# A looped, in-place bitonic sort on VectorE and a looped ScalarE in the last layer of a four-layer graph kernel

## The chip, the cores and the metric

The kernel runs on one core of a Trainium2 chip. The metric is the device time of one execution in microseconds (us), as the median of a few runs. The same inputs are used before and after the change.

## The reference, cut to what matters

The program updates a table of 100000 nodes with 32 features by four graph layers over the same 50000 edges (sorted by `dst`, with `src` in random order):

```
x = layernorm(x + L0(x, src, dst))      # attention: softmax over the edges of a node of cos(x[src], x[dst])
x = layernorm(x + L1(x, edge_index))    # two-layer MLP with batch norm on [x[row], x[col]], summed at row
x = layernorm(x + L2(x, edge_index))    # ten steps of weighted propagation
x = layernorm(x + L3(x, src, dst, edge_attr_3, edge_attr_10, edge_weight))
```

L3 makes, for every edge, 512 and 384 weights by a small MLP (`relu(emb @ w1) @ w2`) and contracts them with the gathered features of its two ends. L1 and L2 sum at `src`, in whose order the edges do not come, so the kernel sorts the edges by `src` itself.

## The kernel before

Edge p·392 + j lies in partition p at place j; the 392 places are cut into `NCH` = 14 chunks of `C` = 28. Rows of node tables are fetched by GpSimd with indirect DMAs, one place (128 rows) per instruction. The program is a row of blocks, each with hand-written streams for the five engines, which meet at the block's end. The helper `Chain` has a semaphore of its own per block: `ch.tick(ins)` lets an instruction increment it and `ch.link(ins)` also makes the next instruction wait for that. In an engine loop (`ch.loop`, `Fori`) the awaited value is worked out in a register (L87), and the branch back stands on L92.

**Block 1** (L636 to L909) does these things side by side. GpSimd gathers x[src] and x[dst] with 784 indirect DMAs (`gather_straight`, L296). VectorE and ScalarE do the *dense pass* (`dense_dve`, L235 to L244; `dense_act`, L215): the layernorm of every node row, in 24 chunks of 128x1024 and a tail, 6 VectorE instructions each. VectorE then does the *sort* (L728 to L785): a bitonic sort of 65536 pairs of key (`K`, the source node) and value (`V`, the edge's end row), laid out 128x512. Stage k has k compare-exchanges, `compare(stride)`, of 7 instructions each (L759 to L765) from buffer 0 to buffer 1 or back; a compare-exchange whose stride is over 512 is done on the transposed tiles, so stages 10 to 16 have two `transpose()` calls each, in which TensorE turns K and V into PSUM (L706 to L708) and VectorE copies them back (L750, L751). That is 136 compare-exchanges in 16 stages and 14 transposes. Behind the sort, SP stores the result and loads it in another layout, and VectorE does the *join* (L790 to L902), a merge network that looks up positions; its swaps use masked copies (L814 to L816). Then come the dot products of the gathered rows (L908, L909).

**Block 11** makes a dense pass over 150000 rows. **Block 13** (L1889 on) is the last layer. First a dense pass, then 14 chunks in which the engines hand work round: TensorE's loop makes a hidden tile for each group t of a chunk (`Q4` = 7), which ScalarE turns through a relu (`hidden`, L2089) for the large products into `psw` and `psx` (L2048, L2060); VectorE multiplies and reduces them (L2228 to L2258); GpSimd gathers and scatters rows in bursts. ScalarE's part is straight: `step(c)` for c = 0 to 13, each with its own waits on a semaphore per chunk.

What the last layer's groups of TensorE are, in its stream (one t is `first` with 4 products and `second` with one hidden product and 4 products):

```
full = nc.tensor.matmul(psw[:, g * 512:(g + 1) * 512], HT[q][:, t * P:(t + 1) * P], w2g[...], start=True, stop=True)
...
full = nc.tensor.matmul(psx[:, g * 512:g * 512 + 384], HT[q][:, t * P:(t + 1) * P], w2g[...], start=True, stop=True)
```

Of the kernel before, what the change touches and what calls it, by code (L numbers as in the profile page):

```python
# [19 lines left out]
I32 = mybir.dt.int32  # L20
ACT = mybir.ActivationFunctionType
AX = mybir.AxisListType.X
# [107 lines left out]
def build(nc, x, src_pe, dst_pe, dst_prev, dst_next, attr3, attr10t, weight, beta, W1, W2, vecs,  # L130
# [37 lines left out]
    with top:  # L168
# [56 lines left out]
        def dense_dve(dve, ch, s, din, dout, tmp, small, ks, total_rows=N):  # L225
# [4 lines left out]
            for k in ks:  # L230
# [14 lines left out]
                dve.wait_ge(y_ready, k + 1)  # L245

# [389 lines left out]
        with ExitStack() as ctx:  # L636

            K, V = ([R3[:, (2 * n + b) * SORTW:(2 * n + b + 1) * SORTW] for b in range(2)] for n in range(2))
            above, diff = (R3[:, 4 * SORTW + n * (SORTW // 2):4 * SORTW + (n + 1) * (SORTW // 2)] for n in range(2))
            sign = R3[:, 5 * SORTW:6 * SORTW]  # L640
            place, bits = (R3[:, n * SORTW:(n + 1) * SORTW].bitcast(I32) for n in (6, 7))
# [3 lines left out]
            placed, turn, turned, sorted_, stored, step1, padded = (sem(ctx, n) for n in (  # L645
                "placed1", "turn1", "turned1", "sorted1", "stored1", "dve_1", "padded1"))
# [16 lines left out]
            with dense_buffers(ctx, "t1", R3[:, SCRATCH:], D, T1W) as (din, dout, tmp, small, ds_), nc.Block() as block:  # L663
# [8 lines left out]
                def _(sp):  # L672
                    sp.wait_ge(sorted_, 1)
                    sp.dma_start(sorted_src[1:EP + 1].rearrange("(p n) -> p n", p=SORTP), K[0][0:SORTP, :]).then_inc(stored, 16)
                    sp.dma_start(sorted_row.rearrange("(p n) -> p n", p=SORTP), V[0][0:SORTP, :]).then_inc(stored, 16)
# [19 lines left out]
                def _(pe):  # L695
# [24 lines left out]
                def _(dve):  # L720
# [6 lines left out]
                    dense_dve(dve, ch, ds_, din, dout, tmp, small, ALLK)  # L727

                    for b, t, pad in ((K, srcD, N), (V, endrow, NE)):
                        ch.link(nc.vector.memset(b[0][:, J:SORTW], float(pad)))  # L730
                        ch.link(nc.vector.tensor_copy(b[0][:, 0:J], t[:, :]))
# [4 lines left out]
                    ch.link(nc.vector.tensor_single_scalar(bits[:, :], place[:, :], 1, ALU.logical_shift_right))  # L736
# [1679 lines left out]
```

## Time and profile before

| What | us |
|---|---|
| median of 3 runs (7883.49 to 7920.53) | 7917.92 |
| profiled execution, its own time | 7983.71 |
| its span | 7981.9 |
| VectorE busy, 4724 instructions | 3935.4 |
| GpSimd busy, 4493 instructions | 4837.4 |
| TensorE busy, matmuls and weight loads | 1063.0 and 487.5 |
| ScalarE busy, 556 instructions | 314.1 |

The span is that of the instructions on the core; the execution's own time is 1.8 us longer. Block 1 runs from some 34 us to 1503 us, block 13 from some 5640 us to the end. Loop control, register and semaphore instructions are not counted as busy. An engine's idle time is put down to what ended it: a name is the instruction waited for, "issue" is time in which it waited for nothing that the profile shows, and "remote" is an event whose sender the profile does not know.

### The profile page before, as it was taken

What the parts mean: (1) busy time and instruction counts of PE and PEld (TensorE: products, weight loads), DVE (VectorE), ACT (ScalarE), POOL (GpSimd) and SP (SyncE); (2) the same over time, 40 slices, a digit from 0 to 9 for tenths busy, and PEclk for the clock granted to TensorE, in tenths of its full rate; (3) what the DMA queues carried; (4) which work ended last, traced back from release to release, by engine and by line L of the source; (5) the groups of instructions that cost most, each with busy time, mean ns of one, the idle gap of its engine ahead of it and who ended that gap; (6) DMA issues with size and microseconds to landing.
All of it is one profiled execution on the core that took longest, in us unless ns stands there. A gap on an engine that the chain in (4) does not pass through costs nothing. (4 is left out here: it accounts for less than half of the span.)

```text
span 7981.9 us, 18597 instructions
## 1 busy us (share of the span) xinstructions
PE 1063.0 (13%) x2157; PEld 487.5 (6%) x2157; DVE 3935.4 (49%) x4724; ACT 314.1 (4%) x556; POOL 4837.4 (61%) x4493
## 2 busy tenths in 40 slices
PE   0000000000000110000000000000025333433453
PEld 0000000000000000000000000000012111211121
DVE  8522248962332293134122492322667556655696
ACT  0000000000000020000000000000000000000010
POOL 6777740157777627757755777677773554654424
PEclk9999999995555555555555555555557666766676
DMA  4100000022322101112232462100320000000000
GB/s 137 20 12 12 12 7 7 6 70 63 86 80 67 34 30 49 13 42 15 16 16 19 67 161 35 10 10 10 104 57 9 12 11 12 12 12 11 12 8 10
DMA packets 229581, 274.69 MB, mean 34 GB/s; under 512 B 104060, under 2 KB 184078, under 8 KB 229246
## 3 DMA queue, kind: packets, MB, share of 16 engines
q0 software_dynamic: 155744, 70.89, 9.5%
q10 hardware_dynamic: 35280, 137.93, 4.8%
q1 hardware_dynamic: 38478, 65.17, 2.2%
q14 instruction: 72, 0.59, 0.0%
q8 instruction: 7, 0.11, 0.0%
HBM read 136.70 MB, written 139.31 MB: 35 GB/s over the span
## 5 line engine op out<-in xcount | busy, mean ns | idle before, releaser
L1981 POOL DMA_INDIRECT R<-T,srcD x392 | 408.1, 1041 | 623.3 <-DVE slot L2331 445.6
L1959 POOL DMA_INDIRECT out_rows<-slot,sidxD x392 | 393.2, 1003 | 387.5 <-issue 211.0
L2048 PE MATMUL psw<-w2g,HT 128*128 128x512 f32 x784 | 498.9, 796 | 376.3 <-DVE R L2233 332.6
L296 POOL DMA_INDIRECT R<-G,srcD x392 | 443.0, 1130 | 128.5 <-issue 119.1
L277 POOL DMA_INDIRECT slot<-T,islot x392 | 417.2, 1064 | 149.9 <-issue 124.0
L1055 POOL DMA_INDIRECT R<-T,srcS x392 | 412.7, 1053 | 154.6 <-issue 123.2
L307 POOL DMA_INDIRECT T<-slot,islot x392 | 411.7, 1050 | 145.5 <-issue 123.3
L296 POOL DMA_INDIRECT R<-in_x,srcD x392 | 416.2, 1062 | 131.0 <-issue 119.7
L296 POOL DMA_INDIRECT R<-in_x,dstD x392 | 417.4, 1065 | 120.7 <-issue 120.7
L1055 POOL DMA_INDIRECT R<-T,dstS x392 | 411.7, 1050 | 121.7 <-issue 121.7
L1981 POOL DMA_INDIRECT R<-T,dstD x392 | 402.4, 1026 | 120.4 <-issue 120.4
L2060 PE MATMUL psx<-w2g,HT 128*128 128x384 f32 x784 | 358.1, 601 | 686.0 <-ACT HT L2089 356.9
L1592 POOL DMA_INDIRECT slot<-UL,islot x252 | 254.7, 1011 | 220.7 <-DMA islot<-srcS 141.1
L1253 DVE STREAM_TRANSPOSE slot<-R 128x896 f32<-128x896 f32 x14 | 15.6, 1112 | 749.8 <-DMA R<-T,dstS 749.8
L2228 DVE TENSOR_TENSOR R<-psx,sdsds 128x1280 f32<-128x1280 f32 x98 | 145.7, 1486 | 405.9 <-DMA X<-R 349.6
L2253 DVE TENSOR_REDUCE T<-R 128x192 f32<-128x3072 f32 x98 | 327.7, 3343 | 0.2
L399 POOL TENSOR_TENSOR R<-R,carry 128x896 f32<-128x896 f32 x14 | 25.3, 1808 | 497.3 <-DVE R L445 449.0
L2228 DVE TENSOR_TENSOR R<-psw,sds 128x1536 f32<-128x1536 f32 x98 | 171.7, 1752 | 248.5 <-remote 208.2
L2048 PEld LDWEIGHTS psw<-w2g,HT 128*128 128x128 f32 x784 | 201.0, 265 | 664.2 <-issue 656.5
L2258 DVE TENSOR_REDUCE T<-R 128x256 f32<-128x2048 f32 x98 | 223.1, 2277 | 0.2
L2060 PEld LDWEIGHTS psx<-w2g,HT 128*128 128x128 f32 x784 | 166.1, 228 | 821.6 <-ACT HT L2089 371.1
L763 DVE TENSOR_TENSOR R<-R 128x256 f32<-128x256 f32 x136 | 57.9, 426 | 310.0 <-remote 261.0
(551 smaller groups left out, 4235.9 us busy)
## 6 DMA issues: line engine op xcount, KB each, us to landing
T<-R ACTq DMA_DIRECT2D x36, 544.0 KB
R<-T ACTq DMA_DIRECT2D x36, 544.0 KB
R<-T ACTq DMA_DIRECT2D x36, 528.0 KB
T<-R ACTq DMA_DIRECT2D x36, 512.0 KB
T<-R ACTq DMA_DIRECT2D x24, 528.0 KB
R<-in_x ACTq DMA_DIRECT2D x24, 512.0 KB
R<-T ACTq DMA_DIRECT2D x24, 512.0 KB
out_rows<-R ACTq DMA_DIRECT2D x24, 512.0 KB
```

Source lines behind the costliest of these rows:

```text
L277: pool.indirect_dma_start(slots[q][:, o:o + width], None, t, bass.IndirectOffsetOnAxis(ap=islots[q][:, n * C + j:n * C + j + 1], axis=0), ...
L296: pool.indirect_dma_start(into[:, j * width:(j + 1) * width], None, table, bass.IndirectOffsetOnAxis(ap=index[:, j:j + 1], axis=0), bounds ...
L307: pool.indirect_dma_start(table, bass.IndirectOffsetOnAxis(ap=islots[q][:, j:j + 1], axis=0), slots[q][:, j * width:(j + 1) * width], None ...
L1055: pool.indirect_dma_start(into[c % 3][:, j * T1W:(j + 1) * T1W], None, T1, bass.IndirectOffsetOnAxis(ap=index[:, e:e + 1], axis=0), bounds ...
L1592: pool.indirect_dma_start(slots[q][:, LAND + j * width:LAND + (j + 1) * width], None, table, bass.IndirectOffsetOnAxis(ap=islots[q][:, C + ...
L1959: pool.indirect_dma_start(out, bass.IndirectOffsetOnAxis(ap=sidxD[:, c * C + j:c * C + j + 1], axis=0), slots[c % 2][:, o:o + D], None, bo ...
L1981: pool.indirect_dma_start(ring[b % RING][:, o:o + D], None, T3, bass.IndirectOffsetOnAxis(ap=index[:, b * C + j:b * C + j + 1], axis=0), b ...
L2048: full = nc.tensor.matmul(psw[:, g * 512:(g + 1) * 512], HT[q][:, t * P:(t + 1) * P], w2g[:, g * 896:g * 896 + 512], start=True, stop=True)
L2060: full = nc.tensor.matmul(psx[:, g * 512:g * 512 + 384], HT[q][:, t * P:(t + 1) * P], w2g[:, g * 896 + 512:(g + 1) * 896], start=True, sto ...
L2228: v.tensor_tensor(o[:, :, 0:n].rearrange("p j (g w u) -> p j g w u", w=8, u=u), w[:, :, 0:n].rearrange("p j (g w u) -> p j g w u", w=8, u= ...
L2253: ch.tick(v.tensor_reduce(T48[:, t * 192:(t + 1) * 192], pr1.rearrange("p (m u) -> p m u", u=16), AX, ALU.add))
L2258: ch.tick(v.tensor_reduce(T64[:, t * 256:(t + 1) * 256], pr2.rearrange("p (m u) -> p m u", u=8), AX, ALU.add))
```

## The change

1. **Sort.** K and V become two halves of one tile `KV` of 128x1024, sorted in place. `swap(stride)` takes the place of `compare`: a comparison of the keys (L786), a copy of the lower halves of both K and V (L788) and two masked copies (L791, L794), 4 instructions with 3 links. Stages 1 to 9 (45 swaps) stay straight. Stages 10 to 16 become an engine loop of 7 turns with 74 VectorE instructions each: 16 swaps (strides 64 to 1 on the transposed tile and 256 to 1 on the other), two transposes with one copy of 128x1024 each (L805), and six instructions for the direction and for a number `group`, added to the keys scaled by `offs`, that keeps apart what is not to be exchanged. In stages 10 to 15, swaps are thus done that the stage does not need, and the count goes from 136 to 157. In the loop two semaphore increments stand in each swap as well.
2. **Dense passes.** `dense_turns` takes the place of `dense_dve` in blocks 1, 11 and 13: two chunks straight, then an engine loop with two chunks a turn (11 turns in blocks 1 and 13, 17 in block 11), then the tail. ScalarE's part stays straight.
3. **Last layer.** ScalarE's 14 steps become an engine loop of two turns of `RING` = 6 steps, and two straight steps. In a step, six of the seven `hidden` calls are an inner loop. Gathered chunks are counted on a semaphore per slot of the ring, not per chunk, and `added` starts at 2.

```diff
+def dense_turns(dve, ch, s, din, dout, tmp, small, turns, total_rows=N):
...
+    def chunk(i, q, n, k, first=False):
...
+        dve.wait_ge(ld[q], i * 16 + 16)
...
+        ch.link(nc.vector.reciprocal(rstd[0:n, :], std[0:n, :]))
+        if not first:
+            dve.wait_ge(st[q], i * 16)
...
+    chunk(0, 0, P, 0, True)
+    chunk(0, 1, P, 1, True)
+    dve.sem_inc(turns, 1)
+    with ch.loop(1, full // 2, 8) as i:
+        for q in range(2):
+            chunk(i, q, P, i * 2 + q)
+    chunk(full // 2, 0, width(full, total_rows), full)
...
-    K, V = ([R3[:, (2 * n + b) * SORTW:(2 * n + b + 1) * SORTW] for b in range(2)] for n in range(2))
...
+    KV, held, sign, offs = room(2), room(2), room(), room()
+    K, V = KV[:, 0:SORTW], KV[:, SORTW:2 * SORTW]
+    place, bits, above = (room().bitcast(I32) for _ in range(3))
+    group = sb(ctx, "group1", [P, SORTW], I32)
-    kT, vT = ps(ctx, "kT", [P, SORTW]), ps(ctx, "vT", [P, SORTW])
+    kvT = ps(ctx, "kvT", [P, 2 * SORTW])
...
-                for q in range(4):
-                    b = slice(q * P, (q + 1) * P)
-                    nc.tensor.transpose(kT[:, b], K[0][:, b], ident[:, :])
-                    last = nc.tensor.transpose(vT[:, b], V[0][:, b], ident[:, :])
+                for q in range(8):
+                    last = nc.tensor.transpose(kvT[:, q * P:(q + 1) * P], KV[:, q * P:(q + 1) * P], ident[:, :])
...
-            dense_dve(dve, ch, ds_, din, dout, tmp, small, ALLK)
+            dense_turns(dve, ch, ds_, din, dout, tmp, small, turns1)
...
-            ch.link(nc.vector.tensor_single_scalar(bits[:, :], place[:, :], 1, ALU.logical_shift_right))
-            ch.link(nc.vector.tensor_tensor(place[:, :], place[:, :], bits[:, :], ALU.bitwise_xor))
-            ch.link(nc.vector.tensor_single_scalar(bits[:, :], bits[:, :], 1, ALU.bitwise_and))
-            turns = [0]
-            now = [0]
-            def transpose():
-                if now[0] == 1:
-                    ch.link(nc.vector.tensor_copy(K[0][:, :], K[1][:, :]))
-                    ch.link(nc.vector.tensor_copy(V[0][:, :], V[1][:, :]))
-                    now[0] = 0
+            v = nc.vector
+            ch.tick(v.tensor_single_scalar(group[:, :], place, 10, ALU.logical_shift_right))
+            ch.link(v.tensor_single_scalar(bits, place, 1, ALU.logical_shift_right))
+            ch.link(v.tensor_tensor(place, place, bits, ALU.bitwise_xor))
+            def swap(stride, looped=False):
...
+                ch.tick(v.tensor_tensor(flag.rearrange("p (n s) -> p n s", s=stride), both[:, 0, :, 0], both[:, 0, :, 1],
+                                        ALU.is_gt))
+                ch.link(v.tensor_copy(kept, both[:, :, :, 0]))
+                if looped:
+                    dve.sem_inc(turns1, 1)
+                ch.link(v.copy_predicated(both[:, :, :, 0], flags, both[:, :, :, 1]))
+                if looped:
+                    dve.sem_inc(turns1, 1)
+                ch.link(v.copy_predicated(both[:, :, :, 1], flags, kept))
+            def direct():
+                ch.link(v.tensor_scalar(sign, bits, -2.0, 1.0, ALU.mult, ALU.add))
+                ch.link(v.tensor_tensor(K, K, sign, ALU.mult))
+            def transpose(n):
                 dve.sem_inc(turn, 1)
-                turns[0] += 1
-                dve.wait_ge(turned, turns[0])
-                ch.tick(nc.vector.tensor_copy(K[0][:, :], kT[:, :]))
-                ch.link(nc.vector.tensor_copy(V[0][:, :], vT[:, :]))
-            def compare(stride):
-                a, b = now[0], 1 - now[0]
...
-                ch.tick(nc.vector.tensor_tensor(df, vv[:, :, 1], vv[:, :, 0], ALU.subtract))
-                ch.tick(nc.vector.tensor_tensor(ab, kk[:, :, 0], kk[:, :, 1], ALU.is_gt))
-                ch.tick(nc.vector.tensor_tensor(kn[:, :, 0], kk[:, :, 0], kk[:, :, 1], ALU.min))
-                ch.link(nc.vector.tensor_tensor(kn[:, :, 1], kk[:, :, 0], kk[:, :, 1], ALU.max))
-                ch.link(nc.vector.tensor_tensor(df, df, ab, ALU.mult))
-                ch.tick(nc.vector.tensor_tensor(vn[:, :, 0], vv[:, :, 0], df, ALU.add))
-                ch.link(nc.vector.tensor_tensor(vn[:, :, 1], vv[:, :, 1], df, ALU.subtract))
-                now[0] = b
-            for k in range(1, LOG + 1):
+                dve.wait_ge(turned, n)
+                ch.link(v.tensor_copy(KV, kvT[:, :]))
+            for k in range(1, 10):
                 if k > 1:
-                    ch.link(nc.vector.tensor_scalar(bits[:, :], place[:, :], k - 1, 1,
-                                                    ALU.logical_shift_right, ALU.bitwise_and))
-                ch.link(nc.vector.tensor_scalar(sign[:, :], bits[:, :], -2.0, 1.0, ALU.mult, ALU.add))
-                ch.link(nc.vector.tensor_tensor(K[now[0]][:, :], K[now[0]][:, :], sign[:, :], ALU.mult))
-                if k > 9:
-                    transpose()
-                    for b in range(k - 1, 8, -1):
-                        compare(1 << (b - 9))
-                    transpose()
-                for b in range(min(k, 9) - 1, -1, -1):
-                    compare(1 << b)
-            if now[0] == 1:
-                ch.link(nc.vector.tensor_copy(K[0][:, :], K[1][:, :]))
-                ch.link(nc.vector.tensor_copy(V[0][:, :], V[1][:, :]))
+                    ch.link(v.tensor_scalar(bits, place, k - 1, 1, ALU.logical_shift_right, ALU.bitwise_and))
+                else:
+                    ch.link(v.tensor_single_scalar(bits, bits, 1, ALU.bitwise_and))
+                direct()
+                for b in range(k - 1, -1, -1):
+                    swap(1 << b)
+            ch.link(v.tensor_single_scalar(place, place, 9, ALU.logical_shift_right))
+            dve.sem_inc(turns1, 1)
+            with ch.loop(0, LOG - 9, 74) as i:
+                ch.link(v.tensor_single_scalar(bits, place, 1, ALU.bitwise_and))
+                ch.link(v.tensor_single_scalar(place, place, 1, ALU.logical_shift_right))
+                direct()
+                ch.link(v.tensor_scalar(offs, group[:, :], float(1 << 18), None, ALU.mult))
+                ch.link(v.tensor_tensor(K, K, offs, ALU.add))
+                transpose(i * 2 + 1)
+                for b in range(6, -1, -1):
+                    swap(1 << b, True)
+                transpose(i * 2 + 2)
+                for b in range(8, -1, -1):
+                    swap(1 << b, True)
+                ch.link(v.tensor_tensor(K, K, offs, ALU.subtract))
+                ch.link(v.tensor_single_scalar(group[:, :], group[:, :], 1, ALU.logical_shift_right))
...
-            dense_dve(dve, ch, ds_, din, dout, dtmp, small, ALLK2, NE)
+            dense_turns(dve, ch, ds_, din, dout, dtmp, small, turns, NE)
...
-    landed = [sem(ctx, f"landed{c}_13") for c in range(NCH)]
+    landed = [sem(ctx, f"landed{k}_13") for k in range(RING)]
...
-            def hidden(r):
-                c, t = r // Q4, r % Q4
-                act.wait_ge(hid, r + 1)
-                nc.scalar.activation(HT[c % 2][:, t * P:(t + 1) * P], psx[:, 0:P], ACT.Relu,
+            def hidden(q, t, after):
+                act.wait_ge(hid, after)
+                nc.scalar.activation(HT[q][:, bass.ds(t * P, P)], psx[:, 0:P], ACT.Relu,
                                      scale=float(10 ** -0.5)).then_inc(hidd, 1)
-            def rows(c):
-                q = c % 2
-                act.wait_ge(landed[c], 32 * C)
-                if c >= 2:
...
-            def step(c):
-                q = c % 2
+            def step(o, k, ahead=2):
+                c, q = o * RING + k, k % 2
                 root(c - 1)
-                if c >= 2:
-                    act.wait_ge(added, c - 1)
...
-                                     ACT.Copy).then_inc(owned, 1)
-                act.wait_ge(owned, 2 * c + 2)
+                act.wait_ge(owned, c * 2 + 2)
                 act.sem_inc(freed, 1)
-                for k in range((c + 2) * Q4 - 1, min((c + 3) * Q4 - 1, NCH * Q4)):
-                    hidden(k)
+                if ahead >= 1:
+                    hidden(1 - q, Q4 - 1, c * Q4 + 2 * Q4)
+                if ahead >= 2:
+                    act.sem_inc(turns, 1)
+                    hidden_rest(q, c * Q4 + 2 * Q4 + 1)
                 act.wait_ge(sct, c + 2)
...
-                if c + 2 < NCH:
-                    rows(c + 2)
+                if ahead >= 2:
+                    n = (k + 2) % RING
+                    rows(n, o * (32 * C) + 32 * C * (2 if k + 2 >= RING else 1))
                 square(c)
...
-            for c in range(NCH):
-                step(c)
+            with act.Fori(0, 2) as o:
+                act.sem_inc(turns, 1)
+                for k in range(RING):
+                    step(o, k)
+            step(2, 0, ahead=1)
+            step(2, 1, ahead=0)
...
+            dve.sem_inc(added, 2)
...
-            dense_dve(dve, ch, ds_, din, dout, dtmp, small, ALLK)
+            dense_turns(dve, ch, ds_, din, dout, dtmp, small, loops)
...
-                dve.wait_ge(added, c + 1)
+                dve.wait_ge(added, c + 3)
```

VectorE's stream in the sort of block 1, one compare-exchange of stage 1 before the change; R is the scratch tile that holds K, V and the flags:

```order
L759 TENSOR_TENSOR R<-R 128x256
L760 TENSOR_TENSOR R<-R 128x256
L761 TENSOR_TENSOR R<-R 128x256
L762 TENSOR_TENSOR R<-R 128x256
L763 TENSOR_TENSOR R<-R 128x256
L764 TENSOR_TENSOR R<-R 128x256
L765 TENSOR_TENSOR R<-R 128x256
```

The same engine in the loop of the changed kernel: the end of the swap of stride 1 on the transposed tile, the second transpose's copy and the first swap behind it:

```order
L794 COPY_PREDICATED R3<-R3 128x512
L87 REGISTER_ALU
L804 REGISTER_ALU
L805 COPY R3<-kvT 128x1024
L87 REGISTER_ALU
L786 TENSOR_TENSOR R3<-R3 128x256
L788 COPY R3<-R3 128x512
L87 REGISTER_ALU
L791 COPY_PREDICATED R3<-R3 128x2x256
L87 REGISTER_ALU
L794 COPY_PREDICATED R3<-R3 128x2x256
L87 REGISTER_ALU
```

Seven instructions over 128x256 have become one of that size and three of 128x512, and in the loop a register operation stands behind each linked one.

ScalarE's stream in the last layer before the change, from the hidden tiles of one step to those of the next; HT is the hidden tile, psx the PSUM tile, th the tanh:

```order
L2089 ACTIVATE HT<-psx 128x128 [waits made0] x6
L2131 ACT_TABLE_LOAD
L2131 ACTIVATE th<-o 128x448 [waits turned1]
L2102 ACTIVATE sds<-R 128x28x16 [waits turned1,back_1]
L2102 ACTIVATE sds<-R 128x28x16
L2104 ACTIVATE v1s<-R 128x28x16 x3
```

And in the loop of the changed kernel, where ISA rows are semaphore instructions:

```order
L2132 ACTIVATE HT0<-psx 128x128
L2137 UNCONDITIONAL_BRANCH
L2137 ISA
L2132 ISA
L2132 ACTIVATE HT1<-psx 128x128
L2137 REGISTER_ALU
L2137 COMPARE_AND_BRANCH
L2179 REGISTER_ALU
L2180 ACT_TABLE_LOAD
L2180 ACTIVATE th<-o16 128x448
```

The six activations of a step that stood one behind the other are now one in an inner loop with its register operation and branch; the order of the work is the same.

## Rows read from the trace of the kernel before

**Rows 1.** Windows, VectorE: stretch, its length, busy us (instructions), clock, DMA share, GB/s

```profile
34.00:217.00 183.00, 163.53 (x157) 1.00 0.47 153
217.00:281.00 64.00, 60.11 (x151) 1.00 0.09 15
281.00:1130.00 849.00, 243.65 (x625) 1.00 0.08 12
1130.00:1253.00 123.00, 108.10 (x281) 1.00 0.00 0
1253.00:1407.00 154.00, 123.31 (x169) 1.00 0.03 11
```

**Rows 2.** Windows, all engines (PE, PEld, DVE, ACT, POOL), two stretches of block 1

```profile
217.00:281.00 64.00, 0.00 (x0) 0.00 (x0) 60.11 (x151) 0.00 (x0) 49.69 (x47) 1.00 0.09 15
281.00:1130.00 849.00, 19.69 (x80) 15.69 (x80) 243.65 (x625) 0.00 (x0) 640.53 (x609) 1.00 0.08 12
```

**Rows 3.** Timeline, GpSimd: the last gather of block 1; start, length, instruction, idle before

```profile
1107.47 1.09 POOL L296 DMA_INDIRECT R<-in_x,dstD  x1 [0.30 <-issue]
```

**Rows 4.** Timeline, VectorE, in the middle of the sort

```profile
603.19 0.43 DVE L759 TENSOR_TENSOR R<-R 128x256 f32<-128x256 f32 x1 [2.04 <-remote]
...
608.79 0.43 DVE L763 TENSOR_TENSOR R<-R 128x256 f32<-128x256 f32 x1 [4.17 <-remote]
610.19 0.43 DVE L764 TENSOR_TENSOR R<-R 128x256 f32<-128x256 f32 x1 [0.97 <-DVE R L763]
...
612.99 0.43 DVE L759 TENSOR_TENSOR R<-R 128x256 f32<-128x256 f32 x1 [2.04 <-remote]
```

**Rows 5.** Timeline, VectorE, early in the sort

```profile
241.75 0.42 DVE L759 TENSOR_TENSOR R<-R 128x256 f32<-128x256 f32 x1
242.09 0.42 DVE L760 TENSOR_TENSOR R<-R 128x256 f32<-128x256 f32 x1
...
244.47 0.42 DVE L759 TENSOR_TENSOR R<-R 128x256 f32<-128x256 f32 x1
```

**Rows 6.** Timeline, VectorE: copies and masked copies of the join

```profile
1343.08 0.43 DVE L814 COPY jd<-R 128x512 f32<-128x512 f32 x1
1343.54 1.29 DVE L815 COPY_PREDICATED R<-R 128x512 f32<-128x512 int32 x1
...
1346.66 0.70 DVE L815 COPY_PREDICATED R<-R 128x512 f32<-128x512 int32 x1
```

**Rows 7.** Timeline, VectorE: a transpose late in the sort

```profile
1223.77 0.43 DVE L745 COPY R<-R 128x512 f32<-128x512 f32 x1
1226.32 0.69 DVE L750 COPY R<-kT 128x512 f32<-128x512 f32 x1 [2.12 <-PE vT L708]
```

**Rows 8.** Timeline, VectorE: end of the sort, start and end of the join

```profile
1252.59 0.43 DVE L785 COPY R<-R 128x512 f32<-128x512 f32 x1
1261.12 0.69 DVE L792 TENSOR_SCALAR R<-jd 49x1024 f32<-49x1024 int32 x1 [6.80 <-DMA R<-sorted_src]
...
1396.04 0.57 DVE L902 TENSOR_TENSOR R<-jd,endrow 128x392 int32<-128x392 f32 x1
```

**Rows 9.** Last layer: windows of all engines, and ScalarE's timeline, late in a burst

```profile
6675.60:6726.10 50.50, 10.79 (x18) 4.95 (x18) 11.23 (x6) 0.30 (x2) 38.79 (x39) 0.60 0.07 12
...
6675.65 0.28 ACT L2089 ACTIVATE HT<-psx 128x128 f32<-128x128 f32 x1 [27.78 <-issue]
6726.08 0.28 ACT L2089 ACTIVATE HT<-psx 128x128 f32<-128x128 f32 x1 [50.15 <-remote]
```

**Rows 10.** Timeline, VectorE: a link in one loop, a branch back of another

```profile
5108.64 1.09 DVE L526 TENSOR_TENSOR t_l<-FS,carry 128x896 f32<-128x896 f32 x1 [0.24 <-DVE islot L540]
5109.87 1.09 DVE L527 TENSOR_TENSOR t_l<-t_l,R 128x896 f32<-128x896 f32 x1
...
4348.50 0.39 DVE L1799 TENSOR_TENSOR R<-R,frep 128x224 f32 x1
4349.33 0.39 DVE L1798 TENSOR_TENSOR frep<-nendS,carry 128x224 f32<-128x224 f32 x1 [0.44 <-DVE R L1799]
```

More of the change, by code:

```diff
@@ new lines, in swap @@
+                    def swap(stride, looped=False):
+                        n = SORTW // 2 // stride
+                        both = KV.rearrange("p (h n t s) -> p h n t s", h=2, t=2, s=stride)
+                        kept = held[:, 0:SORTW].rearrange("p (h n s) -> p h n s", h=2, s=stride)
+                        flag = above[:, 0:SORTW // 2]
+                        flags = flag.rearrange("p (a n s) -> p a n s", a=1, s=stride).broadcast_to([P, 2, n, stride])
+                        ch.tick(v.tensor_tensor(flag.rearrange("p (n s) -> p n s", s=stride), both[:, 0, :, 0], both[:, 0, :, 1],
[7 more added lines that the diff above has]
+                        ch.link(v.copy_predicated(both[:, :, :, 1], flags, kept))
@@ L786, in _ @@
                     dve.sem_inc(sorted_, 1)
-                    v = nc.vector
                     dve.wait_ge(densed, 1)
@@ L1929, in build @@
             (step13, back, loaded, pz, asked, rooted, hid, hidd, w1r, w1u, w2r, w2u, sct, tanhed, spread_, indexed,
-             densed, owned, freed, added, centred, squared, varied, stood, filled, fixgot, fixed, fixsent, loops) = (
+             densed, owned, freed, added, centred, squared, varied, stood, filled, fixgot, fixed, fixsent, loops, turns) = (
                 sem(ctx, n + "13") for n in (
@@ L1933, in build @@
                     "sct", "tanhed", "spread", "indexed", "densed", "owned", "freed", "added", "centred", "squared",
-                    "varied", "stood", "filled", "fixgot", "fixed", "fixsent", "loops"))
-            landed = [sem(ctx, f"landed{c}_13") for c in range(NCH)]
+                    "varied", "stood", "filled", "fixgot", "fixed", "fixsent", "loops", "turns"))
+            landed = [sem(ctx, f"landed{k}_13") for k in range(RING)]
             kept = [sem(ctx, f"kept{q}_13") for q in range(2)]
@@ L2084, in _, with hidden_rest, rows @@
                 def _(act):
-                    def hidden(r):
-                        c, t = r // Q4, r % Q4
-                        act.wait_ge(hid, r + 1)
-                        nc.scalar.activation(HT[c % 2][:, t * P:(t + 1) * P], psx[:, 0:P], ACT.Relu,
+                    def hidden(q, t, after):
+                        act.wait_ge(hid, after)
+                        nc.scalar.activation(HT[q][:, bass.ds(t * P, P)], psx[:, 0:P], ACT.Relu,
                                              scale=float(10 ** -0.5)).then_inc(hidd, 1)
-                    def rows(c):
-                        q = c % 2
-                        act.wait_ge(landed[c], 32 * C)
-                        if c >= 2:
-                            act.wait_ge(sct, c - 1)
-                        both = ring[c % RING].rearrange("p (j t f) -> p j t f", t=2, f=D)
+                    def hidden_rest(q, base):
+                        with act.Fori(0, Q4 - 1) as t:
+                            hidden(q, t, t + base)
+                    def rows(k, turn):
+                        q = k % 2
+                        act.wait_ge(landed[k], turn)
+                        both = ring[k].rearrange("p (j t f) -> p j t f", t=2, f=D)
                         s3 = sds[q][:, :].rearrange("p (j g t u) -> p j g t u", g=3, t=2, u=8)
@@ L2102, in rows @@
                             nc.scalar.activation(s3[:, :, g], both[:, :, :, 0:8], ACT.Copy).then_inc(spread_, 1)
-                        for k in range(3):
-                            nc.scalar.activation(v3[:, :, k], both[:, :, :, 8 + k:32:3], ACT.Copy).then_inc(spread_, 1)
+                        for n in range(3):
+                            nc.scalar.activation(v3[:, :, n], both[:, :, :, 8 + n:32:3], ACT.Copy).then_inc(spread_, 1)
                     def root(c):
```

56 lines of the change are left out of this document (36 added, 20 removed).

## The prediction

> **What bounds the kernel now.** I read the page's engine shares first: no engine is busy all the time, so the limits change from stage to stage. I then cut block 1 into windows [rows 1]. The same VectorE runs 151 instructions in 64 us of the early sort, then only 625 in 849 us, and 281 in 123 us at the end. So there is a slow stretch from about 281 to 1130 us in which VectorE is busy for 244 us of 849. It lies under GpSimd's gathers and ends some 20 us after the last of them [rows 3]; in it GpSimd issues 609 instructions, nearly one for each of VectorE's 625 [rows 2]. TensorE and the DMA engines are close to idle, so what is short is neither work nor bandwidth.
>
> The timeline tells what an instruction costs there. Behind L759 to L762, issued together, the engine sits for 4.17 us, behind L763 alone for 0.97, behind the two L764 and L765 for 2.04; a whole compare-exchange of seven takes from 603.19 to 612.99, 9.8 us [rows 4]. That is 1.40 us for each instruction whatever it does, and 849/625 = 1.36 over the stretch, GpSimd's own pace being 849/609 = 1.39. Early in the sort the same seven take 2.72 us [rows 5]. The price is per VectorE instruction, not per element and, as the gaps grow with the instructions ahead of them, not per wait.
>
> The last layer has the same pace on another engine. Late in a burst of gathers, one group t of TensorE, 18 products and 18 weight loads, takes 50.4 us between two of ScalarE's hidden activations: 36 x 1.40 [rows 9]. TensorE runs from a loop there, with register operations for its wait values, and these take no turn: the 36 account for all of it. Two things follow: a loop does not escape the pace, and sequencer operations do not seem to pay it.
>
> The Trainium skill's page "NOTIFIC — the notification-queue block", section "Overflow: three behaviours, one of which stalls the engine", says that the block's internal pipeline always holds its producers back rather than lose a record, so that records can throttle an engine. No row here names that as the cause, and the sum does not use it.
>
> All of the sort is on the path. Behind its last copy at 1252.59 comes a DMA round trip of 8.1 us to 1261.12, then the join to 1396.04 [rows 8], then dot products whose gathers ended at 1108.56 [rows 3]. What the sort saves, the block saves, until its end reaches the gathers' end.
>
> **The sort, step by step.** *Counts.* Before: 151 + 625 + 281 = 1057 VectorE instructions from 217 to 1253 [rows 1]. After: 45 straight swaps of 4 with 27 for directions, one shift, about 207; and 7 x 74 = 518 in the loop; 725 in all. Elements do not fall: at full pace a swap is 0.34 for the comparison [rows 5], 0.46 for the copy and 2 x 0.73 for the masked copies (0.70 and a gap of 0.03), 2.3 us, and with strides 1 and 2, whose masked copies I price at the 1.29 of the join's first ones, 3.46 [rows 6]. So unthrottled it is no better than the 2.72 of before, and 157 swaps are more than 136. The gain is wholly in fewer instructions where each has a fixed price.
>
> *Start.* The dense pass is now a loop. A branch back costs some 0.3 to 0.4 us beyond a normal link (4348.50 + 0.39 to 4349.33) and a link with its register 0.14 instead of 0.04 [rows 10]; 11 turns make +5 us, so the sort starts at 222.
>
> *Straight part.* 17 swaps at 3.46, 28 at 2.30 and 27 instructions near 0.55: 138 us at full pace.
>
> *Onset of the slow pace.* No row says what starts it. Before, it came when VectorE had run 151 instructions against GpSimd's 47 [rows 2], an excess of about 104. If the excess decides, then at 207/138 = 1.5 instructions a us less 0.735, it takes 136 us, to about 358. If time decides, it comes at the same 281 to 286. Both are kept.
>
> *Loop.* Late onset: 518 x 1.36 = 704 us, from 360 to 1064. Early onset: at 286 some 96 instructions are done, 629 are left, 621 fit before 1130, and the sort ends near 1134. A turn takes about 100 us slow and about 55 at full pace (4 x 3.46 + 12 x 2.30, two transposes of 2.55 plus a copy of 1.22 taken from the doubled 0.69 [rows 7], six small instructions, registers).
>
> *Join.* It moves under the gathers if the onset is late: 57 us of it run at the slow pace, 42 instructions instead of the 63 that 169/154 [rows 1] would give, so it loses about 15. End of join: late 1064 + 8 + 135 + 15 = 1222, a gain of 174; early 1134 + 8 + 135 = 1277, a gain of 119. I take 155, nearer the late one, since in the dense pass (157 instructions in 183 us, [rows 1]) gathers ran too and nothing was slow: the pace wants a lead of VectorE.
>
> **The other edits.** *Dense loop of block 13* stands ahead of the layer's steps: +4. *Block 11*: its pass lies under that block's own gathers, so nothing; without that cover 17 turns at the same price, +7. *ScalarE as a loop*: per hidden activation a semaphore wait, a register operation and a branch instead of one wait, bounded by 0.1 (the link in a loop) and 0.44 (the branch back) [rows 10]. ScalarE waits 27.8 and 50.2 us between activations in the bursts [rows 9] and TensorE has products of its own queued ahead of the tile it needs; VectorE waits for those, not for ScalarE. Hidden, then; 98 activations at 0.3 would make +30 if the cover failed. I take +3, for starts of steps. The waits moved onto ring slots and `added` + 2 change no order.
>
> The loops branch back. The Trainium skill's page "Runtime: NRT & Kernel Launch", section "Instruction fetch mechanics", has a taken branch outside the fetched pages stall for a fetch. Here the branch back of another loop cost 0.44 us of idle time [rows 10]; by the rule each turn could cost more, and no row here shows a page's fetch.
>
> **Sum.** -155 + 4 + 3 = -148 against the profiled execution of 7983.7, which is 0.8% above the median of the runs. Against that median, 7917.9 - 148 = **7770**.
>
> **Rivals.** *(a) Sequencer operations also take turns; slower.* The skill's same NOTIFIC page, section "The implicit engine gate", says that at full tracing every instruction emits a record, which would count them. From rows: a turn of the loop has, beside its 74 instructions, about 60 register operations and 34 semaphore increments, 168 in all. At 1.40 each a turn takes 235 us; from 360 to 1130 that is 3.3 turns, the other 3.7 at 55 end near 1335, 82 later than before, and with the +7 the time is about 8005. It decides from a turn of 157 us on, that is 0.6 us for each of the 94. Against it: the 36 x 1.40 of rows 9 leave nothing for register operations. For it: VectorE's own were never seen under a gather at the slow pace, and increments are denser here than there. 14%.
>
> *(b) The loops escape the pace.* If slowness came from feeding straight code, 7 turns at 55 end the sort near 745, the block would end with the gathers near 1118 instead of 1503, and the time would be about 7540. Against it: TensorE's loop in the last layer. 7%.
>
> *(c) The price is per wait.* Compare and swap both have three links, so 112 looped swaps at 9.8 reach beyond 1130, and the sort ends near 1245: no change, about 7917. Against it: 4.17, 2.04 and 0.97 in rows 4. 7%.
>
> *(d) The ScalarE loop is on the path*, +30: 7800. It stays in the main case's range.
>
> **How the numbers follow.** Main case 72%, 7770; its own range is 7745 (late onset) to 7840 (early onset and d). Rival (a) 14%, (b) 7%, (c) 7%. The range leaves out (b) and the full (a), takes in (c) and adds some room for the masked copies: 7690 to 7920. A measurement here tells about 0.5% (40 us) from no change. Faster: main and (b), less 1 for an (a) at a half price: 78%. Same: (c) and that part, 8%. Slower: 14%.
>
> **What would show it.** VectorE's instructions in the sort near 725 and none of L759 to L765; a loop turn of about 100 us while gathers run and about 55 after; masked copies at 0.70 or 1.29; sort end between 1064 and 1140, join end between 1220 and 1280; the last layer's span within 10 us. The prediction is wrong if a turn under the gathers is over 150 us (a), or near 55 (b), or if GpSimd's gathers end later than 1108 because VectorE's register work takes their turns.

## The result, and the profile after the change

| kernel | median us (runs) | lowest to highest |
|---|---|---|
| before | 7919.22 (10) | 7852.78 to 7935.50 |
| changed | 7682.36 (10) | 7638.06 to 7824.71 |

The ratio is 0.9693, with a 95% interval of 0.9659 to 0.9726: faster by some 3%, where 7770 and a range from 7690 to 7920 had been forecast. The changed kernel's executions fall into two groups, six at 7638 to 7688 and four at 7785 to 7825, and the ratio is that of the lower group. The kernel before has no such groups. The profiled execution of the changed kernel took 7793.16 us (span 7791.3) and belongs to the upper group, so its trace alone does not explain the ratio; a later execution (e11) is one of the lower. The forecast lies between the two groups, where none of the ten executions is.

The windows of VectorE in the changed kernel's trace answer to [rows 1] (stretch, length, busy us with instructions, clock, DMA share, GB/s):

```profile
218.00:281.00 63.00, 60.38 (x93) 1.00 0.09 15
281.00:366.00 85.00, 81.33 (x129) 1.00 0.08 11
366.00:538.00 172.00, 140.67 (x223) 1.00 0.08 12
650.00:1048.00 398.00, 138.23 (x220) 1.00 0.08 12
```

Three turns of the loop at full pace take 172 us, three at the slow pace (VectorE waits behind every one or two instructions, as in [rows 4]) 398. The kernel before was slow from 281 us on; here the slow pace comes only at about 540. Its timeline answers to [rows 4]:

```profile
801.91 0.73 DVE L794 COPY_PREDICATED R<-R 128x512 f32<-128x512 int32 x1 [2.07 <-issue]
803.29 0.43 DVE L786 TENSOR_TENSOR R<-R 128x256 int32<-128x256 f32 x1 [0.65 <-DVE R L794]
803.63 0.42 DVE L788 COPY R<-R 128x512 f32<-128x512 f32 x1
806.11 0.72 DVE L791 COPY_PREDICATED R<-R 128x512 f32<-128x512 int32 x1 [2.06 <-issue]
808.91 0.72 DVE L794 COPY_PREDICATED R<-R 128x512 f32<-128x512 int32 x1 [2.08 <-issue]
```

A swap lasts 7.00 us (801.91 to 808.91), 5 x 1.40, though it has 4 engine instructions. The fifth item is found by counting the other kind: two semaphore increments (L790, L793) and three register operations (L87) make five sequencer operations (operations that the engine's instruction sequencer does by itself). In the trace these five begin 1.40 us apart, at 802.53, 803.93, 805.34, 806.75 and 808.14. The trace's rows for the increment on L790, first for 370 to 480 us and then for 700 to 1000 (count, duration in ns as min/median/max, first and last start):

```profile
L790 DVEq EVENT_SEMAPHORE  x32: 21/21/21, 373.3 to 476.0; - x32
...
L790 DVEq EVENT_SEMAPHORE  x36: 690/700/709, 699.6 to 997.1; - x36
```

The same operation takes 0.021 us at full pace and 0.70, half a beat of 1.40, at the slow one.

The end of the sort and of the join, against [rows 8]:

```profile
1049.00 0.43 DVE L830 TENSOR_SCALAR group<-group 128x512 int32<-128x512 int32 x1 [0.72 <-DVE R L829]
...
1062.17 0.87 DVE L836 TENSOR_SCALAR R<-jd 49x1024 f32<-49x1024 int32 x1 [7.06 <-DMA R<-sorted_src]
...
1223.85 0.57 DVE L946 TENSOR_TENSOR R<-jd,endrow 128x392 int32<-128x392 f32 x1
```

The join ends at 1224, 172 us earlier. The next block's first gather carries the same 172:

```profile
1521.98 1.28 POOL L1099 DMA_INDIRECT R<-T,srcS  x1 [31.58 <-DVE srcS L1221]
```

In the kernel before that row is

```profile
1694.06 1.29 POOL L1055 DMA_INDIRECT R<-T,srcS  x1 [31.43 <-DVE srcS L1177]
```

**The lower group (trace of e11).** The same rows of an execution of the same kernel with a span of 7617.7 us, the only trace of that group (VectorE's window over the loop, the sort's end, the last gather of block 1 and the first of the next block):

```profile
366.00:766.00 400.00, 328.11 (x518) 1.00 0.07 12
```

```profile
765.72 0.43 DVE L830 TENSOR_SCALAR group<-group 128x512 int32<-128x512 int32 x1
```

```profile
1146.48 1.00 POOL L329 DMA_INDIRECT R<-in_x,dstD  x1 [0.30 <-issue]
...
1359.30 1.28 POOL L1099 DMA_INDIRECT R<-T,srcS  x1 [31.39 <-DVE srcS L1221]
```

All seven turns run at full pace, the sort ends at 766, and now the gathers' end at 1147 is what the block waits for; the last dot product starts 8 us behind it, and the next block's first gather stands 213 us behind it. That first gather is 335 us earlier than in the trace before.

Where the difference of the spans comes from, by four marks in each trace (the next block's first gather; block 11's first and last gather; VectorE's memset that begins the last layer's steps; the end):

| stretch | trace after (7791.3) | trace of e11 (7617.7) |
|---|---|---|
| to the next block's first gather | -172.1 | -334.8 |
| from there to block 11's gathers | +1.4 | -0.9 |
| block 11's gathers | +8.7 | +10.1 |
| from their end to the last layer's steps | +4.5 | +4.6 |
| the last layer's steps | -33.1 | -43.2 |
| sum (of spans, from 7981.9) | -190.6 | -364.2 |

### The profile page after: what moved, and what is told of

Read it like the earlier page. It is cut to its first block and busy times, and to the rows that moved or that the text cites. A ratio compares the mean times of both kernels' runs of the same rounds, so it can differ in the third digit from the quotient of the medians.

```text
span 7791.3 us, 19799 instructions
## 1 busy us (share of the span) xinstructions
PE 1062.3 (14%) x2157; PEld 485.0 (6%) x2157; DVE 3990.5 (51%) x4399; ACT 315.4 (4%) x557; POOL 4877.9 (63%) x4493
## 5 line engine op out<-in xcount | busy, mean ns | idle before, releaser
L329 POOL DMA_INDIRECT R<-G,srcD x392 | 451.7, 1152 | 128.6 <-issue 119.1
```

The costliest lines, as they stand in the source:

```text
L329: pool.indirect_dma_start(into[:, j * width:(j + 1) * width], None, table, bass.IndirectOffsetOnAxis(ap=index[:, j:j + 1], axis=0), bounds ...
```

## The experiments

Each was compared with the kernel before on the same chip, so only ratios and traces are compared across chips. The turns of the loop (or the last seven stages, where they are written out), from the starts of their first instructions, in us:

```
after       57.6  57.4  57.5 111.3 133.0 135.8 130.9
e1          57.4  57.3  96.6 135.8 135.8 135.8 130.9
e2          57.0  57.1  72.9 128.1 135.1 135.8 130.9
e8          57.4  60.7 131.5 136.5 135.8 135.1 127.5
e11         57.4  57.3  57.2  57.3  57.3  57.2  56.4   same kernel as after, e1, e8
e4          53.0  53.2  53.3  53.2  53.4  53.4  53.1   straight
e12         53.2  53.1  53.2  53.4  53.2  53.5  53.1   straight, nothing else
e5          60.2 122.9 180.7 180.0 181.4 101.4  58.6   increments doubled
e6          55.4  55.4  55.3  55.4  55.3  55.3  54.4   copies for increments
e7          56.9  56.7  56.6  56.6  56.6  56.6  55.7   gathers held back
e9          61.6  63.1  62.1  61.7  62.0  61.4  62.0   straight, five increments
e10         54.8  54.8  54.8  54.8  54.8  54.8  54.6   straight, two copies
```

**e1, the changed kernel again.** 

> The changed kernel once more, to see where its time stands in an execution without the long step. Theory A: block 1 gives 172 us (its end near 1330 against 1503) and block 11 takes 9 back, whatever the execution; what the runs show beyond these 163 lies in the last layer, where some of the chunks that take 160 us each (slow pace) take about 110 to 125 instead. Then the last layer's chunks sum to 60 to 130 us less than before. Rival B: the sort itself ends earlier than the 1053 us of the first profile in such executions. Time near 7665; block 1's end within 5 us of 1330 by A, near 1240 by B.

 Measured: ratio 0.9718 (0.9666 to 0.977), 7652.98 to 7814.34 in 6 runs, and again the trace is one of the upper group. The slow pace starts in the third turn, near 500 us, the next block's first gather is at 1559. Block 1 thus gives 135 us here and 172 in the trace after: theory A, by which it gives 172 whatever the execution, fails. One of the six, at 7721.38, lies between the two groups. Nothing on the lower group could be read from it.

**e2, the sort alone** (dense passes and ScalarE straight, as before). 

> The kernel before with the sort's change alone: no looped dense passes, ScalarE's last layer straight. Theory A (the gain outside block 1 is the last layer's own variation, not ScalarE's loop): 163 to 240 us less than the kernel before, 7680 to 7755, with the sort's end at 1048 (5 us earlier than with the looped dense pass). Rival C (the loop of ScalarE brings 60 to 80 us): only the 172 of block 1, 7745 to 7760.

 Measured: 0.9643 (0.9604 to 0.9683), 7602.53 to 7814.60, the same spread, with executions at 7661.73, 7732.31 and 7777.87 in between. The sort ended at 1078 us in its trace, not at 1048, since the slow pace started earlier than in the trace after. The whole gain, and the spread, belong to the sort.

**e3, ScalarE's loop alone.** 

> The kernel before with ScalarE's last layer as a loop, alone. Theory A: within 20 us of the kernel before (7900 to 7940), steps of the last layer at 160 us as before. Rival C: 60 to 80 us less, 7840 to 7860, by steps that leave the slow pace.

 Measured: 1.0021 (0.9988 to 1.0053). The first nine steps of the last layer, from one tanh of ScalarE to the next, take 160.5 to 161.3 us, and 159.8 to 161.2 in the kernel before, one of 150.9 apart. Rival C falls. Its trace showed something that I had not looked for: with the very sort of the kernel before, VectorE was still fast here between 281 and 350 us,

```profile
281.00:350.00 69.00, 58.57 (x154) 1.00 0.07 12
400.00:1080.00 680.00, 189.10 (x484) 1.00 0.07 12
```

where [rows 1] has it slow from 281. The start of the slow pace is not fixed by the code.

**e4, the sort written out.** The loop becomes Python's:

```diff
-                    with ch.loop(0, LOG - 9, 74) as i:
+                    for i in range(LOG - 9):
```

with plain `swap(1 << b)`. 

> The changed kernel with the seven turns of the sort written out: the same 725 VectorE instructions, no register operations, no added semaphore increments. My first reading (1.40 us for each engine instruction once slow, started by a lead of about 104): slow from about 358 us on, 518 x 1.40 = 725 us, sort end near 1090, time 30 us over the changed kernel. New theory D (each of the two kinds, engine instructions and sequencer operations, is let through one per 1.40 us, and the slow pace starts when the records of both together, at about 1.5 engine instructions a us or less, overrun a store): without sequencer operations the straight swaps at 1.5 instructions a us never or only late reach the slow pace, the sort ends near 740, the block with the gathers near 1145 and the time is 180 us under the changed kernel, near 7480.

 Measured: 0.9654 (0.9618 to 0.9689), 7601.62 to 7673.13, with no upper group. The sort ended at 738 us. Theory D's stage and sort end are met; its time, 7480, is not: the 180 us were reckoned against the trace of the upper group and then taken off a time of the lower one.

**e5, more sequencer operations.**

```diff
                         if looped:
                             dve.sem_inc(turns1, 1)
+                            dve.sem_inc(turns1, 1)
```

> The changed kernel with each semaphore increment in a looped swap doubled (4 for 2). The two-track theory (at the slow pace, engine instructions and sequencer operations are each let through one per 1.40 us, side by side, so that a piece of code takes 1.40 times the larger of its two counts): a looped swap has 4 engine instructions and 7 sequencer operations, so 9.8 us for 7.0, a slow turn about 126 x 1.40 = 176 us for 133, and the slow pace starts earlier than 510 us, near 430; sort end near 1180, time 120 us over the slow executions of the changed kernel. Rival (only the engine's instructions pay, the long turn of 133 us is due to something else): the slow turn stays at 133.

 Measured: 1.0006 (0.9983 to 1.0029). A slow turn takes 180.0 to 181.4 us with the 74 engine instructions unchanged, and the slow pace starts in the second turn. The price by the larger of two counts holds, and it is enough to give the whole gain back; all ten executions took 7987.97 to 8052.67.

**e6, engine instructions in place of increments**: each `dve.sem_inc(turns1, 1)` of a swap becomes `v.tensor_copy(spare[:, :], eps1[:, :])`. 

> The changed kernel with each semaphore increment in a looped swap replaced by a VectorE copy of 128x1 (which carries the wait): 6 engine instructions and 3 sequencer operations in a swap for 4 and 5. Two-track theory: 6 x 1.40 = 8.4 us a swap, a slow turn about (74 + 32) x 1.40 = 148 us. Rival (sequencer operations alone are slowed in a loop): 3 x 1.40 = 4.2 or the full-pace 2.7 us a swap, a slow turn under 100 us.

 Measured: 0.984 (0.9781 to 0.99), runs at 7701.87, 7842.57, 7889.40 and 7938.31; the one with the trace never was slow, so the 148 us were not tested. Inconclusive on the price; its times are as two-sided as those of the changed kernel.

**e7, the gathers held until the sort ends** (`pool.wait_ge(sorted_, 1)` ahead of them). 

> The changed kernel with GpSimd's gathers of block 1 held until the sort has ended. All theories in which the slow pace comes from the gathers: no slow turn, each of the seven near 57 us, the sort ends at about 365 + 7 x 57.5 = 768. If the pace comes from the number of instructions VectorE has issued: it still falls near 530. The time is some 550 us longer in any case, since 1070 us of gathers start at 768.

 Measured: 8392.26 us in one run, all turns at 55.7 to 56.9. That is what every theory says in which the gathers bring the slow pace. By itself it shows little, since in e11 all turns are fast beside the gathers too; what shows it is e13 below. The run took 369 us more than the kernel before has as its median on that chip and 466 more than e8, where some 550 had been expected.

**e8, one more execution of the changed kernel.** 

> The changed kernel, one look, for a trace of an execution near 7660. Expected if it is one: the sort at full pace through all seven turns, its end near 770, block 2's first gather near 1375 instead of 1522 to 1559. If it is one near 7790: a third sample of when the slow pace starts, after 530 and 510.

 Measured: 7926.02 us in one run, on a chip where the kernel before has a median of 8023.31; slow from about 480 us, the end of the second turn, on.

**e9, a straight sort with five increments per swap** (two ahead of each masked copy, one behind). 

> The in-place sort written out, with five semaphore increments added to each swap of the last seven stages: no loop, no register operation, the same count of sequencer operations as in the loop. If sequencer operations of any kind bring and price the slow pace (two-track theory): it starts near 510 to 550 us as in the loop, and a slow stage takes about 82 x 1.40 = 115 us for 53; sort end 150 to 300 us later than without the increments. If the loop itself (registers, branch back) does it: all stages near 55 to 60 us, sort end near 760.

 Measured: 0.9642 (0.9585 to 0.97), stages of 61.4 to 63.1 us, never slow:

```profile
L790 DVEq EVENT_SEMAPHORE  x112: 21/21/21, 372.5 to 794.9; - x112
```

My expectation failed: increments at 1.3 a us, beside 1.2 engine instructions, do not bring the slow pace. The loop's 1.7 a us (97 in 57.4 us), with its register operations among them, sometimes do. Which of the two differences counts is not told apart.

**e10, a straight sort with two small copies per swap.** 

> The in-place sort written out, with two VectorE copies of 128x1 added to each swap of the last seven stages: 106 engine instructions a stage at 1.9 a us, hardly any sequencer operations. The kernel before issues 2.36 a us and falls into the slow pace after 64 to 130 us. If the threshold is a rate below 1.9: the slow pace starts within the seven stages and a slow one takes 106 x 1.40 = 148 us. If it lies above 1.9: 55 us a stage throughout, sort end near 752.

 Measured: 0.9586 (0.9508 to 0.9663), 54.8 us a stage throughout. 1.9 engine instructions a us pass; the 2.4 of the sort before don't. This sort has 949 VectorE instructions, 224 more than those of e4 and e12, and a stage takes 54.8 us for 53.2: where the slow pace does not start, the count costs next to nothing.

**e11, another execution of the changed kernel.** 

> One more look at the changed kernel, for a trace of an execution in the lower group of its times (7640 to 7690 on the first chip). If it is one: the seven turns near 57 us each, sort end near 768, block 2's first gather near 1370. Otherwise a slow turn of 136 us again from 480 to 580 us on.

 Measured: 7619.52 us in one run. It is the execution of the lower group shown above: turns of 56.4 to 57.4 us, the sort's end at 766, the next block's first gather at 1359 where some 1370 had been expected.

**e12, the straight in-place sort and nothing else.** 

> The kernel before with the in-place sort of 725 instructions written out, and nothing else of the change. From the first chip's straight version (7641 us, with the looped dense passes and ScalarE loop): the same within 20 us, since both other parts were worth 0.2% alone. Relative to the kernel before: 0.962 to 0.968, lower than the changed kernel, and without its spread of 150 us.

 Measured: 0.9648 (0.9605 to 0.9691), 7556.09 to 7643.45 in 6 runs. With e4 it is the version to keep: on e4's chip the straight sort ran at 7601.62 to 7673.13 beside 7652.98 to 7814.34 for the changed kernel (e1), with no upper group; the best of e2, which has the looped sort too, was 7602.53.

**e13, long pauses in the gathers of the kernel before.**

```diff
             for c in range(NCH):
                 pool.sem_inc(begun, 1)
+                if pause is not None and c in (6, 10):
+                    pause()          # 40 memsets of 128x512 on GpSimd, each waited for
```

> The kernel before with two pauses in GpSimd's gathers of block 1, ahead of chunks 6 and 10, each 40 small memsets of GpSimd (some 20 to 30 us). Store theory: at about 490 us the slow pace ends during the pause (after some 20 us, as at the end of the gathers, where it lasts from 1108 to 1130), and begins again 64 to 130 us after the gathers resume; the sort ends 60 to 150 us earlier than 1200 to 1253. Held-state theory: the slow pace ends in the pause, and may stay away for longer, or come back at once. If nothing in the gathers matters to it: no change but the gathers' end 50 us later.

 Measured: 0.9836 (0.9759 to 0.9912). VectorE's windows before, in and behind the first pause, and behind the second:

```profile
400.00:497.00 97.00, 26.59 (x68) 1.00 0.07 13
497.00:522.00 25.00, 17.25 (x47) 1.00 0.00 1
522.00:590.00 68.00, 57.15 (x142) 1.00 0.07 12
600.00:820.00 220.00, 63.27 (x160) 1.00 0.07 12
851.00:920.00 69.00, 61.83 (x160) 1.00 0.07 12
940.00:1080.00 140.00, 39.87 (x105) 1.00 0.07 12
```

0.7 instructions a us before the pause; 1.9 in it; then, though the gathers go on as before, 2.1 to 2.3 for another 70 us; then 0.7 again, and the same once more behind the second pause. The pauses last 25 us (from 497.3) and 29 (from 821.0). In the second, GpSimd's own memsets begin 1.40 us apart from 824.67 to 834.47, and back to back from about 837 on, so GpSimd can be held to the same beat, and that for some 15 us behind its gathers; in the first pause nearly all of them are back to back. The sort's end, at 1200 to 1253 in the traces of e3, e14 and before, is at 1091. That the slow pace ends in each pause and comes back under the gathers, twice in one trace, shows that the gathers bring it. It looks like a lead that is used up and given back, which is the store theory: a store of unknown kind fills while VectorE runs ahead and drains while the gathers rest. The interval of the ratio lies clear of 1, by 0.9 to 2.4%. A kernel can buy fast stretches by pausing its gathers.

**e14, short pauses** (4 memsets, the first 2.5 us long). 

> The same with 4 memsets in each pause (2 to 3 us). Store theory: the backlog behind some 20 us is not drained in 3 us, so the slow pace goes on and the time is that of the kernel before within 0.5%. Held-state theory: a short break can end it too, and the sort then ends earlier.

 Measured: 0.9963 (0.9926 to 0.9999), no fast stretch behind the pauses, the next block's first gather at 1688.8. A pause of 2.5 us is not enough.

## Why the prediction was wrong, point by point

**The cause of the gain was right in part.** It lies in the sort (e2) and in the slow pace that the gathers bring (e13). Once slow, the gain is fewer items at 1.40 us each, as said. But in the lower group, and in all executions of the written-out sort, the slow pace never starts, and there the number of instructions has no such price (e10). What is left as the cause is that the new sort issues them at a lower rate; no run slows the sort of before down, so this is argued and not shown. The counts held (725), and so did the full-pace figures: masked copies of 0.70 and 1.30 us, a turn of 57.4 for the predicted 55, the straight part 143 for 138.

**The join's end fits only by two errors that cancel.** Predicted for the late onset was 1222, measured 1224. Two steps behind it failed.

- *Loop: 518 x 1.36, "a turn takes about 100 us slow".* It takes 131 to 136. Price and item were mis-set: what counts is the larger of the two counts, and a turn has 97 sequencer operations in the trace (34 increments, 60 register operations and three on the branch's line) against 74 engine instructions; 97 x 1.40 = 135.8. Rival (a) had the counting of sequencer operations right and the adding wrong: 235 was never seen. Rows 9 fit the rule of the larger count and could not tell it from mine, since TensorE's 36 stood beside only 4 of the other kind; I read "take no turn" where the rows said "fewer than the engine's". In e5, 32 more increments make 129 x 1.40 = 180.6, and the turns took 180.0 to 181.4. The Trainium skill's page "NOTIFIC — the notification-queue block", section "The implicit engine gate", has every instruction emit a record at full tracing. The turns agree in so far as sequencer operations count too, though beside the engine's and not on top of them; whether records are the cause no run here shows.
- *"Onset of the slow pace": 281 or 358.* This is the step that made the time wrong. I had one onset from one trace and took it for a property of the code. The sort of before turns slow at 281 in one execution and beyond 350 in another (e3); the changed one at 480, 500, 515 and 540 and, in e11, never. Both forecast onsets were too early for every trace of the changed kernel. The measured ratio is that of the lower group, in whose one trace the pace never comes: there block 1 gives 335 us against the same execution of before, where the sum had 155. I named the bound "time or lead" and left out a third: that a slower issuer may stay below what is let through.

**Rival (b), 7%, is what the lower group does**, for another reason than I gave. Loops do not escape: slow turns exist in the same code. The slow pace only does not start. Its price was off too. I took the block to end 10 us behind the gathers, 385 us earlier. It is 335: the last dot product starts at 1154.5 in e11 and at 1490.0 in the kernel before. The gathers themselves end at 1147, not 1108, which takes 39 of the 50 us. The rest is the way from the last gather to the block's end: 8 us to the last dot product and some 13 on from it (1490 to 1503 before), where I had put 10. The prediction named later gathers as a sign that VectorE's register work takes their turns. That is not so: in e12, which has none, they end at 1145 as well.

**The reference execution was not typical.** It is 64 us above the median, and I scaled by nothing but the difference. A large part of that is probably its own early onset: in e3, with the sort of before, the next block's first gather is at 1640.7, 53 us earlier. Against that one, block 1 gains 119 in the trace after and 281 in e11. With about 15 us back for the other stretches, but without the last layer's, the median of before gives 7815 and 7652, near the two groups; this is an estimate that takes e3's block 1 as typical.

**The other edits.** The looped dense pass ahead of the sort cost 3 to 5 (first loop turn at 360.5 to 360.7 us without it, 363.5 to 365.7 with it and with gathers beside), as said; in block 13 4.5, as said. *"Block 11: nothing"* was wrong: its 392 gathers take 561 to 562 us in the six traces with the straight pass and 568 to 571 in the ten with the looped one (1130 ns each before, 1152 after), so the +7 "without cover" is what it costs, though the pass isn't waited for. ScalarE's loop: +3 said, 0.2% measured with an interval on both sides of nothing. The hidden activation late in a burst waits as in [rows 9]:

```profile
6569.84 0.28 ACT L2132 ACTIVATE HT<-psx 128x128 f32 x1 [50.12 <-remote]
```

**The branch rule.** The Trainium skill's page "Runtime: NRT & Kernel Launch", section "Instruction fetch mechanics", let one fear a stall for each branch back. A looped turn of 57.3 against a straight stage of 53.2 leaves 4.1 us for the 95 more sequencer operations of a turn, the branch among them, so no large stall is there.

**Still open.** What decides, execution by execution, whether the looped sort falls into the slow pace, and what the store behind it is. Nor does any run tell whether the recording of the profile takes part in the slow pace. Also the last layer: its steps take 2025 to 2144 us over all traces, by steps that leave the 160 us. With the same straight ScalarE they take 2115 in the kernel before and 2025 to 2030 in e2, e12 and e13; the four traces from the chip of e5 to e8 have 2141 to 2144, so the chip probably has a part in it. No edit here was shown to cause it, and the 33 and 43 us in the table above are within this spread.

## What to carry to other kernels

Where an engine is slow while it is neither busy nor waiting for data, divide the stretch by its instructions and, apart from them, by its register and semaphore operations: the larger count times a fixed beat may be the whole time. Then cutting instructions pays more than cutting elements, and a loop can give it back through its sequencer operations; here the same in-place sort written out was as fast as the loop's best and had no slow group. And look at the rate: where straight code issued 1.4 to 1.9 instructions a us the slow pace did not start, and 224 more of them then cost 1.6 us a stage. Before one trace's onset is used as a number, look at a second execution.

## What the runs showed of the hardware that I had not expected

- Under GpSimd's indirect gathers, VectorE once slow gets one engine instruction and, side by side, one sequencer operation per 1.40 us (turns of 135.8 us for 97 operations, of 180 to 181 for 129). A semaphore increment then takes 0.70 us in the trace and not 0.021. GpSimd's own memsets keep the same beat for 10 us behind its gathers in one of the two pauses of e13.
- The slow pace seems to need a rate: 2.4 engine instructions a us brought it in all four traces of that sort, within 65 to 180 us; 1.4 (e4, e12) and 1.9 (e10) did not, in a trace each and in 16 executions by their times; 1.3 with 1.7 sequencer operations is on the edge.
- A pause of 25 to 30 us in the gathers buys VectorE about 70 to 90 us at full pace; one of 2.5 us nothing.
- GpSimd pays as well: 784 gathers end at 1108 beside a VectorE that is slow from 281 or 380 us on, and at 1141 to 1159 beside a fast one.
